# Expert part of an audio tower: one table visit for the last routing, casts of m on VectorE for six items, last two low parts on VectorE

### Which function is being tuned?

```python
logits = x @ router_w + router_b
probs = jax.nn.softmax(logits, axis=-1)
top_w, top_idx = jax.lax.top_k(probs, 42)
top_w = jax.nn.softmax(top_w, axis=-1)
comb = zeros((N, 64)).at[arange(N)[:, None], top_idx].set(top_w)
h = gelu(einsum('td,edh->teh', xt, w1) + b1)     # 128 -> 256
y = einsum('teh,ehd->ted', h, w2) + b2           # 256 -> 128
out = einsum('ted,te->td', y, comb)
```

### Which lines change?

The three multiplications that make the probabilities of the last routing move from one VectorE operation to three ScalarE activations with a scale, ahead of the second exponentials; the first exponentials move from item 17 to item 18, so that both stand in one visit to the exponential table; the later routing stages move back by one to five items. `m_hi` of items 7, 8, 14, 15, 17 and 18 is cast by VectorE. The split of one stage of weights moves from items 18 and 19 to items 20 and 21. The low parts of items 382 and 383 move from GpSimd to VectorE.

```diff
@@ -438,8 +438,8 @@
             "sum_up": 0, "gate": 0, "mean2": 3, "center2": 5, "sq2": 6, "var2": 4, "rsqrt2_scalar": 8, "rsqrt2_vector": 8,
             "newton2": 9, "root2": 8, "norm2": 8, "out_proj": 8, "residual": 11, "mean3": 9, "center3": 11, "sq3": 12,
             "var3": 12, "rsqrt3_scalar": 15, "rsqrt3_vector": 15, "newton3": 15, "root3": 14, "norm3": 14, "logits": 14, "x_high": 16,
-            "x_low": 17, "top": 16, "exp": 17, "probs": 17, "exp_again": 18, "drop1": 18, "drop2": 18, "drop3": 19,
-            "weights": 20, "cw_high": 22, "cw_low": 21, "comb_flip": 22, "comb_out": 25,
+            "x_low": 17, "top": 17, "exp": 18, "probs": 18, "exp_again": 18, "drop1": 19, "drop2": 22, "drop3": 23,
+            "weights": 24, "cw_high": 25, "cw_low": 26, "comb_flip": 27, "comb_out": 29,
         }
@@ -854,6 +854,11 @@
                 last.then_inc(ev["ex_ready"], 1)
             if hit(at, "exp_again", when):
+                if when is TAIL:
+                    act.wait_ge(ev["nsrec_ready"], done(b))
+                    for i in range(3):
+                        last = act.activation(qn[:, i, 0:EXPERTS], ex[:, i, :], ACT.Copy, scale=srec[:, i:i + 1])
+                    last.then_inc(ev["qn_ready"], 1)
                 act.wait_ge(ev["qn_ready"], done(b))
                 for i in range(3):
                     last = act.activation(ew[:, i, :], qn[:, i, 0:EXPERTS], ACT.Exp, scale=-1.0, bias=srec[:, i:i + 1])
@@ -898,14 +903,17 @@
             if hit(at, "probs", when):
                 dve.wait_ge(ev["ex_ready"], done(b))
                 dve.wait_ge(ev["ew_ready"], done(b - 1))
+                if when is TAIL:
+                    dve.memset(qn[:, :, EXPERTS:QCOLS], 1.0)
                 dve.reciprocal(wrec[:], ssum[:]).then_inc(ev["srec_ready"], 1)
                 dve.wait_ge(ev["srec_ready"], done(b))
                 dve.scalar_tensor_tensor(out=srec[:], in0=wrec[:], scalar=-2.0, in1=wrec[:], op0=ALU.mult, op1=ALU.add
                                          ).then_inc(ev["nsrec_ready"], 1)
-                dve.wait_ge(ev["nsrec_ready"], done(b))
-
-                dve.tensor_tensor(qn[:, :, 0:EXPERTS], ex[:], over_experts(srec[:]), ALU.mult)
-                dve.memset(qn[:, :, EXPERTS:QCOLS], 1.0).then_inc(ev["qn_ready"], 1)
+                if when is WHEN:
+                    dve.wait_ge(ev["nsrec_ready"], done(b))
+
+                    dve.tensor_tensor(qn[:, :, 0:EXPERTS], ex[:], over_experts(srec[:]), ALU.mult)
+                    dve.memset(qn[:, :, EXPERTS:QCOLS], 1.0).then_inc(ev["qn_ready"], 1)
             for r in range(ROUNDS):
                 if hit(at, f"drop{r + 1}", when):
@@ -1206,6 +1214,18 @@
             eng.wait_ge(lo_ready[who], done(per * group + LO_ON[:j].count(who)))
+        LAST_UNIT = GROUPS * PASSES - 1
+        LAST_LOWS = (GROUP - 2, GROUP - 1)
+
+        def wait_last_lo(pe, j):
+
+            pe.wait_ge(lo_ready["dve"], done(LO_ON.count("dve") * (LAST_UNIT + 1) + j - LAST_LOWS[0]))
+
+        def last_low(dve, j):
+            dve.wait_ge(hi_ready, done(GROUP * LAST_UNIT + j))
+            dve.wait_ge(down_done, done(GROUP * LAST_UNIT + j - BUFS))
+            dve.tensor_tensor(m_lo[j % BUFS][:], m[j % BUFS][:], m_hi[j % BUFS][:], ALU.subtract).then_inc(lo_ready["dve"], 1)
+
         def wait_split(pe, grp, count):
             if grp < EARLY:
@@ -1238,7 +1258,10 @@
         def down(pe, k, grp, j, last, into):
             pe.wait_ge(hi_ready, done(GROUP * k + j))
-            wait_lo(pe, k, j)
+            if isinstance(k, int) and k == LAST_UNIT and j in LAST_LOWS:
+                wait_last_lo(pe, j)
+            else:
+                wait_lo(pe, k, j)
             for h in range(HALVES):
                 w_h, w_l = (weight(part, 1, grp, j, h) for part in range(2))
                 pe.matmul(into[:, 0:WIDE], w_h, m_hi[j % BUFS][:, h, :], start=False, stop=False)
@@ -1332,6 +1355,14 @@
             act.wait_ge(down_done, done(n - BUFS))
             act.copy(m_hi[j % BUFS][:], m[j % BUFS][:]).then_inc(hi_ready, 1)
+        CAST_BY_VECTOR = (7, 8, 14, 15, 17, 18)
+
+        def high_vector(dve, n, j):
+            dve.wait_ge(m_ready, done(n))
+            dve.wait_ge(hi_ready, done(n - 1))
+            dve.wait_ge(down_done, done(n - BUFS))
+            dve.tensor_copy(m_hi[j % BUFS][:], m[j % BUFS][:]).then_inc(hi_ready, 1)
+
         def copy_rows(act, b, source=turned):
             act.wait_ge(o_flipped, done(b))
             act.wait_ge(stored, 16 * STORES * b + BIAS)
@@ -1347,7 +1378,9 @@
                     if n > 0:
                         if n == 1:
                             act.wait_ge(ev["summed"], done(LAST))
-                        high(act, n - 1, (j - 1) % GROUP)
+                        if n - 1 not in CAST_BY_VECTOR:
+                            act.wait_ge(hi_ready, done(n - 2))
+                            high(act, n - 1, (j - 1) % GROUP)
                     chains(act, post_scalar, n)
                     if k == len(OPENING) - 1 and j == 4:
                         copy_rows(act, 0, opening_y[0])
@@ -1432,14 +1465,18 @@
                 for j in range(GROUP):
                     n = GROUP * k + j
                     weigh(dve, k, j, cast_bank(k))
+                    if n in CAST_BY_VECTOR and n != TAIL["probs"]:
+                        high_vector(dve, n, j)
                     if n > 0 and LO_ON[(j - 1) % GROUP] == "dve":
                         low(dve, n - 1, (j - 1) % GROUP)
-                    for part, at in zip(parts, (2, 5)):
+                    for part, at in zip(parts, (4, 6) if k == 2 else (2, 5)):
                         if j == at:
                             split_high(dve, *part)
                         if j == at + 1:
                             split_low(dve, *part)
                     chains(dve, post_vector, n)
+                    if n == TAIL["probs"]:
+                        high_vector(dve, n, j)
                     if k == len(OPENING) - 1 and j == 1:
                         add_up(dve, 0, GROUP * k - 1, opening_y[0])
@@ -1452,8 +1489,9 @@
                     low(dve, n - 1, (j - 1) % GROUP)
                 if between and u == 0 and j == 1:
                     between()
-            if end and tail and LO_ON[GROUP - 1] == "dve":
-                low(dve, n, GROUP - 1)
+                if end and tail and j == GROUP - 1:
+                    for last_j in LAST_LOWS:
+                        last_low(dve, last_j)
         def gpsimd_opening(pool):
             for k in range(len(OPENING)):
@@ -1464,7 +1502,7 @@
         def gpsimd_group(pool, b, grp, u, tail, end, between=None):
             for j in range(GROUP):
-                if LO_ON[j] == "pool":
+                if LO_ON[j] == "pool" and not (end and tail and j in LAST_LOWS):
                     low(pool, EXPERTS * b + GROUP * grp + j, j)
 
```

### Where does the old version spend its time?

The page is one execution under the profiler, slowest core; times in us unless marked ns, Lnnn a source line. Parts: engine busy times, 40 slices in busy tenths (PEclk is TensorE's granted clock), DMA queues, the critical chain, the costliest instruction groups (busy, mean ns, idle before and its releaser), DMA issues.

```text
span 1541.7 us, 21798 instructions
## 1 busy us (share of the span) xinstructions
PE 1436.9 (93%) x6441; PEld 724.6 (47%) x6441; DVE 1116.6 (72%) x1235; ACT 1222.2 (79%) x1868; POOL 985.0 (64%) x566
## 2 busy tenths in 40 slices
PE   8797888988977889999999999999999999999997
PEld 5454554554544434444444444444444444444443
DVE  1887999999999957899998555555555555555553
ACT  2778778778765588888888888888888888888885
POOL 1177797797796565667666656665556556666564
PEclk9899999999999999999999999999999999999999
DMA  3022222232222100111110000000000000000000
GB/s 92 31 60 59 55 70 65 54 69 64 55 74 71 40 14 14 42 56 55 42 55 14 8 7 1 0 1 8 1 0 1 7 0 0 0 1 7 1 0 8
DMA packets 39572, 46.36 MB, mean 30 GB/s; under 512 B 5836, under 2 KB 37310, under 8 KB 39486
## 3 DMA queue, kind: packets, MB, share of 16 engines
q1 hardware_dynamic: 39486, 45.30, 10.9%
HBM read 43.57 MB, written 1.71 MB: 29 GB/s over the span
## 4 chain that ended last, share of the span: by engine, by line
PE 50%; POOL 25%; issue 17%; DVE 4%; ACT 3%; DMA 1%; POOLq 0%; SPq 0%; ACTq 0%; DVEq 0%
POOL m_lo L1420 12%; PE ysum L1244 7%; POOL hc L778 7%; PE ysum L1245 7%; PE ysum L1246 7%; PE pair L1235 7%; PE pair L1237 7%; PE pair L1236 7%; PE pair L1630 2%; DVE hs L766 1%; POOL dt_q L602 1%; POOL rs L418 1%; PE ysum L681 1%; POOL yb L638 1%; PE post L789 1%
## 5 line engine op out<-in xcount | busy, mean ns | idle before, releaser
L1420 POOL TENSOR_TENSOR m_lo<-m,m_hi 128x990 f16<-128x990 f32 x288 | 620.6, 2156 | 368.8 <-ACT m_hi L1333 367.9
L1327 ACT ACTIVATE m<-pair,b_T 128x495 f32<-128x495 f32 x768 | 488.6, 673 | 119.9 <-PE pair L1237 118.6
L1333 ACT CAST m_hi<-m 128x990 f16<-128x990 f32 x384 | 387.8, 1010 | 22.6 <-DVE m L1414 21.8
L1414 DVE TENSOR_TENSOR m<-m,pre 128x990 f32<-128x990 f32 x216 | 254.9, 1184 | 175.2 <-ACT m L1327 163.9
L1414 DVE TENSOR_TENSOR m<-m,post 128x990 f32<-128x990 f32 x168 | 198.7, 1184 | 148.9 <-ACT m L1327 148.8
L1244 PE MATMUL ysum<-m_hi,w_all 128*128 128x495 f16 x768 | 287.5, 374 | 10.0 <-POOL m_lo L1420 6.6
L1235 PE MATMUL pair<-x_hi,w_all 128*128 128x495 f16 (+1 forms) x768 | 286.8, 373 | 2.1 <-DVE yb L874 1.4
L1246 PE MATMUL ysum<-m_hi,w_all 128*128 128x495 f16 x768 | 286.9, 374 | 0.0
L1236 PE MATMUL pair<-x_lo,w_all 128*128 128x495 f16 (+1 forms) x768 | 286.6, 373 | 0.0
L1237 PE MATMUL pair<-x_hi,w_all 128*128 128x495 f16 (+1 forms) x768 | 286.6, 373 | 0.0
L1245 PE MATMUL ysum<-m_lo,w_all 128*128 128x495 f16 x768 | 286.3, 373 | 0.0
(11 more groups left out here) (284 smaller groups left out, 1402.5 us busy)
## 6 DMA issues: line engine op xcount, KB each, us to landing
cs<-c_rows SPq DMA_DIRECT2D x128, 185.5 KB, 3.0
stage<-in_L_ffn_w_dram SPq DMA_DIRECT2D x32, 512.0 KB, 3.9
out_dram<-o_rows SPq DMA_DIRECT2D x6, 192.0 KB
rows<-in_x_dram SPq DMA_DIRECT2D x1, 704.0 KB, 7.8
rows<-in_x_dram SPq DMA_DIRECT2D x1, 512.0 KB, 6.0
wrow<-in_L_tok_W_dram SPq DMA_DIRECT2D x1, 320.0 KB, 3.1
out_dram<-o_rows SPq DMA_DIRECT2D x5, 55.5 KB
rows<-in_x_dram SPq DMA_DIRECT2D x1, 256.0 KB, 3.4
```

The lines of the kernel that those rows point to most:

```text
L1327: act.activation(m[j % BUFS][:, h, :], up_bank[j % 2][h][:, 0:WIDE], ACT.Gelu, scale=1 / (XSCALE * WSCALE), bias=b1_T[:, bass.ds(BLOCKS * ...
L1333: act.copy(m_hi[j % BUFS][:], m[j % BUFS][:]).then_inc(hi_ready, 1)
L1414: dve.tensor_tensor(m[j % BUFS][:], m[j % BUFS][:], bank[:, 0:WIDE].unsqueeze(1).broadcast_to([P, HALVES, WIDE]), ALU.mult).then_inc(m_rea ...
L1420: eng.tensor_tensor(m_lo[j % BUFS][:], m[j % BUFS][:], m_hi[j % BUFS][:], ALU.subtract).then_inc(lo_ready[LO_ON[j]], 1)
```

### What were the times without the change?

| | before |
|---|---|
| median of 3 runs, us (lowest to highest) | 1544.11 (1543.9 to 1549.17) |
| profiled execution, us (its span) | 1543.48 (1541.7) |
| TensorE busy, share of the span | 93% |
| ScalarE, VectorE, GpSimd busy | 79%, 72%, 64% |
| mean Gelu half, cast to m_hi (ScalarE), us | 0.673, 1.01 |
| low part on GpSimd, mean; on VectorE, each, us | 2.156; 1.18 |
| cast of m_hi after item 7's Gelu; table load for the norm behind it, us | 544.92 to 545.93; 545.95 |
| same for item 14 | 569.21 to 570.22; 570.23 |
| Gelu of item 18, and of item 19, begin at, us | 583.48; 589.08 |
| three second exponentials of item 18 together, us | 0.83 |
| last multiply by the weight ends, last two casts end, us | 1526.74; 1526.42 and 1527.79 |
| matmul spacing at full clock; 580.17 to 582.24 and 593.87 to 595.93, us | 0.21; 0.41 |
| granted TensorE clock, 575 to 580, 580 to 585, 585 to 590, 590 to 595, 595 to 600 us | 0.91, 0.75, 1.00, 0.77, 0.88 |
| TensorE idle by its busy time, 560 to 580, 580 to 600, 600 to 610, 610 to 630 us | 2.31, 2.75, 0.36, 0.00 |

### What was expected?

TensorE was taken to bound the expert part, losing time only where the last sequences' norms and routing run between items and at the end. Gains of 2.0 + 1.0 + 1.5 + 1.4 = 5.9 us gave 1538.2 us, range 1534.5 to 1542.5.

### Did it help?

Change in run time: -0.35%.

| | before | after |
|---|---|---|
| median, us (lowest to highest), 8 runs each | 1544.35 (1542.43 to 1552.18) | 1540.99 (1537.11 to 1542.95) |
| profiled execution, us (its span) | 1543.48 (1541.7) | 1542.66 (1540.9) |
| first Gelu of the experts begins, us of the span | 516.96 | 520.41 |
| from there to the end of the span, us | 1024.73 | 1020.46 |
| from there to the end of the last matmul down, us | 1015.18 | 1010.87 |

The ratio of after to before is 0.9965, 95% interval 0.995 to 0.998: 3.1 to 7.7 us less, 5.4 in the middle. The two profiled spans differ by 0.8 us only, because the part that the change does not touch took 3.45 us longer in the execution that was profiled after; from the first Gelu on, 4.3 us are gone. So places in the two traces are compared from that Gelu, not from the start of the span.

A forecast was written before the change was run, and what follows sets the result against it.

The forecast's parts named there:

- Items 7 to 9: Two 1.01 us casts leave ScalarE ahead of the norm, so waits for cen and VectorE low parts shrink: 2.0 us.
- Items 14 and 15: The table load comes 1.0 us earlier, and so should xn, on which the logits waited 1.6 us: 1.0 us gained.
- Items 17 to 24: Two table loads go, three scaled copies come, one 5.9 us block replaces two; fewer low-part and half-clock losses: 1.5 us.
- The end: Items 382 and 383: low parts on VectorE end near 1529.1, so TensorE's last six matmuls begin 1.4 us earlier.
- The rival: Routing: long block starves TensorE some 3 us more, clock halves, VectorE's casts delay multiplies; 1548 us; slower given 0.03.

### Why was the prediction right in its number, and where its reasons failed?

The forecast was 1538.2 us, 5.9 below before, range 1534.5 to 1542.5. Measured: 1540.99, 3.4 us below by the medians, 5.4 by the ratio, and 4.3 us from the first Gelu on in the profiles. Direction and range held; that the number came close is in part luck, as the sum below shows. The main cause of the gain is the casts on VectorE. With all six back on ScalarE and the rest of the change kept, the kernel took 1546.36 us against 1546.28 for the kernel before, ratio 1.0001, and item 34's matmuls down began 6.5 us later than in the changed kernel. With the six casts kept and the single table visit undone, together with the stages that moved with it, it took 1538.36 us against 1544.91, ratio 0.9959: all of the gain.

The lead below is how much earlier than in the kernel before an item's first matmul down begins, both counted from the first Gelu. A block is a time in which ScalarE is busy with the exponentials and their table loads and no Gelu runs.

- **Items 7 to 9, said to give 2.0 us by taking two casts out of ScalarE's way: held.** 1.7 us (the lead goes from 0.36 to 2.05 us; without casts it stays 0.36). The wait for `cen` is gone. The longest wait for a VectorE low part lost 0.3 us and not 1.0.
- **Items 14 and 15, said to give 1.0 us: held.** TensorE's wait for `xn` fell from 1.6 to 0.7 us. Between the kernels without any casts and with those of items 7 to 15, the lead at item 17 differs by 2.6 us, 0.9 more than at item 14.
- **Items 17 to 24, said to give 1.5 us through the single table visit: won, but more, and not through the visit alone.** The block was sized well, 5.74 us for 5.9. The lead grew by 2.6 us from item 17 to item 26 (by 1.7 in the execution that had no half-clock stretch ahead of item 17). But the prediction put this down to the visit and counted the casts of items 17 and 18 only as a load on VectorE. Of the 3.3 us of waits that it drew on, 1.1 stood at item 3, where nothing was changed. With the visit kept and those two casts alone back on ScalarE, the lead fell by 1.4 us from item 17 to item 26, item 34 began 3.9 us later, and the kernel took 1543.77 us (ratio 0.9986 against before). With the casts kept and two visits, the lead fell by 0.3 us over the same items, in an execution that also had no half-clock stretch ahead of item 17. Neither wins there alone; both together do. TensorE's longest stop from item 17 on shows it: 2.26 us for item 18's low part before, 2.27 with the visit but without those two casts, 1.96 with the casts and two visits (for item 19's), 1.16 with both. So does the granted clock from 74 to 80 us after the first Gelu, in and behind that stop: 0.72, 0.50, 0.72 and 1.00. The two other profiles with both also have 1.00. What of this is the visit, and what the later stages and the weight split that moved with it, was not separated.
- **Why the two casts matter.** ScalarE casts an item behind the next item's Gelu, so item 18's cast comes behind the last block and behind Gelu 19, with two visits as with one. Cast by VectorE, it was done 2.4 us before the block ended. Without the casts the long block costs more than the two short ones: TensorE waited 1.3 us for Gelu 19, against 0.5 before.
- **What the prediction did not look at: the stages behind the visit.** The lead was 5.5 us at item 26 and 3.1 at item 29. The change moved the flip of the weights from item 22 to 27 and their copy from 25 to 29, from three items apart to two, and ScalarE waited 2.18 us in front of the copy. With the copy at item 30 a loss of 1.2 us went away, and the kernel took 1539.18 us (ratio 0.9951). The other 1.2 us stand where GpSimd is late with the low parts of items 25 to 27 and the weights' own low part (1.53 us for an operation that took 0.55 before); that was read from the trace and not tried. With two visits, whose stages stay at their old items, nothing is lost there. So the visit with the casts won 2.1 us up to item 26, between two executions that both had full clock ahead of item 17, and its moved stages gave 2.4 back. As built, it gains nothing.
- **The end, said to give 1.4 us: held.** 1.48 us; with the two low parts back on GpSimd it was 17.58 us from item 376 to the end of the last matmul down, as before, in place of 16.10.
- **The rival, a block that starves TensorE, its clock at half, 1548 us: its first half shows in the kernel without the casts.** There 59 matmuls started in a stretch of 20 us, against 69 before and 84 in the changed kernel, at a mean granted clock of 0.76, 0.83 and 0.98, and from the first Gelu to the end it took 2.2 us more than before. Its other half, that VectorE's casts push the multiplies late, did not decide the time: with the casts the kernel is faster.

The sum from item 7 to the end of the matmuls: 1.7 and 0.8 us won by item 16, 2.6 more by item 26, 2.4 given back by item 34, 0.3 lost further on, 1.5 won at the end: 3.9 us. The predicted 5.9 is 2.0 above it: 2.4 given back and 0.3 further on that it did not have, 0.5 less in the first two terms, and 1.2 more in the last two. Errors of both signs offset in part, and that is the luck in it. A further blur is the clock. Whether a half-clock stretch falls ahead of item 17 moved that item by 1.7 us and item 34 by 0.85 us in one and the same program, so the terms of the middle items are uncertain by about as much.

### What carries over to other kernels?

When an engine is out for a long table visit, look at which work queued behind it another engine waits for, and move that first. Taking two casts off ScalarE's list was worth 3.9 us at item 34. Merging two visits into one won only together with them, 2.1 us, and lost 2.4 us again through the stages moved behind it. After moving a chain of pinned stages, look at the spacing of each producer and its consumer, to the last one: a copy pinned two items behind its flip in place of three cost 1.2 us. Compare small changes from a common event in the trace, as the untouched part of these profiles differed by 3.45 us, and compare the granted clock of the stretch as well.

### What did the runs show of the hardware?

The same cast of 128 x 990 from float32 to float16 took VectorE 0.68 us or up to 2.33 us, where ScalarE's took 1.00 to 1.08. VectorE in after:

```profile
546.59 2.33 DVE L1364 CAST m_hi<-m 128x990 f16<-128x990 f32 x1
551.46 0.68 DVE L1364 CAST m_hi<-m 128x990 f16<-128x990 f32 x1
569.45 2.33 DVE L1364 CAST m_hi<-m 128x990 f16<-128x990 f32 x1
572.90 1.56 DVE L1364 CAST m_hi<-m 128x990 f16<-128x990 f32 x1
580.72 0.68 DVE L1364 CAST m_hi<-m 128x990 f16<-128x990 f32 x1
586.06 0.68 DVE L1364 CAST m_hi<-m 128x990 f16<-128x990 f32 x1
```

and GpSimd in after:

```profile
546.32 2.07 POOL L1453 TENSOR_TENSOR m_lo<-m,m_hi 128x990 f16<-128x990 f32 x1 [2.47 <-ACT m_hi L1356]
...
569.18 2.06 POOL L1453 TENSOR_TENSOR m_lo<-m,m_hi 128x990 f16<-128x990 f32 x1 [3.01 <-ACT m_hi L1356]
571.86 2.07 POOL L1453 TENSOR_TENSOR m_lo<-m,m_hi 128x990 f16<-128x990 f32 x1 [0.61 <-DVE m_hi L1364]
```

Each slow cast began while GpSimd was in a low part and ended 0.5 us behind it (548.92 after 548.39, 571.78 after 571.24, 574.46 after 573.93); the three fast ones met none at their start. The Trainium skill states, in SBUF — State Buffer, section "Who interferes with whom", that a VectorE operation in a mode that uses both of its ports contends with GpSimd, that whoever issues first gets the shared pair for its whole instruction while the other is fully blocked, and that casts can enter such a mode. The three slow casts agree. That a cast costs 0.68 us or 2.33 by GpSimd's timing was not in the prediction, which had at most 1.18. Here even two casts of 2.33 us, of items 7 and 14, did not undo the gain: with the four casts of items 7 to 15 the lead at item 17 was 2.98 us, and without them 0.39.

The clock of TensorE was not the same in two executions of one program: up to item 381, the kernel with the last low parts on GpSimd is the changed kernel, and from 58 to 66 us after the first Gelu its granted clock was 1.00, where the changed kernel's was 0.79.
